# The one-hots of a quad: four comparisons with a scalar per partition and an accumulator written, in place of one comparison of two tensors

## The edit

Each tile of the quad gets a comparison of its own, of the window numbers WI with one value of REL per partition. Each comparison also adds 0.0 and writes the sum of its row to one column of a new tile HITS, which nothing reads. The last one raises s_oh.

```diff
+        HITS = sb("HITS", [128, OH_N * QT])
...
-                    e.tensor_tensor(OH[q % OH_N][0:p, 0:n, :], WI[0:p, 0:WIN].unsqueeze(1).to_broadcast([p, n, WIN]),
-                                    REL[0:p, t0:t0 + n].unsqueeze(2).to_broadcast([p, n, WIN]),
-                                    ALU.is_equal).then_inc(s_oh, 1)
+                    for k in range(n):
+                        ins = e.tensor_scalar(OH[q % OH_N][0:p, k, :], WI[0:p, 0:WIN], REL[0:p, t0 + k:t0 + k + 1], 0.0,
+                                              ALU.is_equal, ALU.add, accum_out=HITS[0:p, q % OH_N * QT + k:q % OH_N * QT + k + 1])
+                    ins.then_inc(s_oh, 1)
```

## The program it belongs to

```python
h = relu(layernorm(x))                                # [12500, 128]
C = 0.5 * (cos(edge_weight * pi / 10) + 1)            # [212500]
W = (ssp(edge_attr @ w1 + b1) @ w2 + b2) * C[:, None] # [212500, 128]
msg = (h @ lin1)[src] * W
agg = segment_sum(msg, dst, num_segments=12500)       # the part that the one-hots serve
out = x + (ssp(agg @ lin2 + lin2b) @ lin + linb)      # ssp(x) = softplus(x) - log 2
```

## Where the time went without the edit

| | before |
|---|---|
| median of 3 runs | 2723.28 us (2715.79 to 2726.92) |
| the profiled execution: own time / span | 2730.38 / 2728.4 us |
| granted clock, mean | 0.735 |
| PE busy | 1622.1 us (59%) |
| GpSimd busy | 1572.5 us (58%) |
| VectorE busy | 1083.1 us (40%), 3434 instructions |
| ScalarE busy | 891.1 us (33%) |

### Its profile

How to read it: one execution, slowest core, us unless ns; L and a number is a source line. 1 busy time by engine, 2 the same in 40 slices (tenths; PEclk the granted TensorE clock), 3 DMA queues, 4 the chain that set the end, 5 groups by cost and what they waited for, 6 DMA issues and landing times.

```text
span 2728.4 us, 44400 instructions
## 1 busy us (share of the span) xinstructions
PE 1622.1 (59%) x12854; PEld 1265.3 (46%) x12855; DVE 1083.1 (40%) x3434; ACT 891.1 (33%) x1524; POOL 1572.5 (58%) x1648
## 2 busy tenths in 40 slices
PE   1536666656565566555565665565655655656657
PEld 1524455534444454444454444454544444444546
DVE  1724444433343334333343333343433333433337
ACT  0525333322333232333232333223333322323335
POOL 7054666656656565666566566565665655655650
PEclk6767777777766777677677777677776677877769
DMA  4441222122222221222222222222222222221231
GB/s 149 142 157 46 62 63 70 52 66 63 66 64 67 64 72 54 70 63 63 67 61 64 68 61 70 67 59 61 71 58 67 64 65 65 59 67 56 67 86 29
DMA packets 114291, 190.00 MB, mean 70 GB/s; under 512 B 32762, under 2 KB 61645, under 8 KB 113921
## 3 DMA queue, kind: packets, MB, share of 16 engines
q0 software_dynamic: 52576, 107.73, 14.2%
q1 hardware_dynamic: 61473, 79.43, 9.8%
HBM read 174.23 MB, written 12.80 MB: 69 GB/s over the span
## 4 chain that ended last, share of the span: by engine, by line
SPq 38%; issue 35%; PE 16%; another core or an unknown queue 4%; DVE 3%; ACT 2%; DMA 2%; DVEq 0%; ACTq 0%
SPq L353 30%; SPq L349 6%; PE PW L715 5%; PE PA L728 5%; PE PX L698 3%; PE PW L712 2%; SPq L299 1%; DMA AT<-attr_t 1%; ACT XG L414 1%; DVE XG L601 1%; DMA XR<-x 1%; PE PF L754 0%; DVEq L575 0%; PE PX L659 0%
## 5 line engine op out<-in xcount | busy, mean ns | idle before, releaser
L392 POOL DMA_INDIRECT XG<-xp_scratch,IX x1587 | 1519.0, 957 | 1062.8 <-issue 490.2
L728 PE MATMUL PA<-OH,XG 128*64 128x64 f32 x6572 | 459.0, 248 | 554.8 <-issue 553.1
L449 ACT ACTIVATE TB<-PX 128x512 f32<-128x512 f32 x416 | 244.2, 587 | 1650.9 <-PE PX L698 930.7
L601 DVE SCALAR_TENSOR_TENSOR XG<-PW,CC,XG 128x128 f32<-128x128 f32 x1643 | 461.4, 343 | 544.9 <-remote 487.1
L728 PEld LDWEIGHTS PA<-OH,XG 128*64 128x64 f32 x6572 | 340.5, 155 | 663.0 <-issue 639.6
L715 PEld LDWEIGHTS PW<-W,TB 128*128 128x128 f32 x3322 | 593.5, 251 | 30.7 <-issue 0.3
L715 PE MATMUL PW<-W,TB 128*128 128x128 f32 x3322 | 579.1, 332 | 0.0
L698 PE MATMUL PX<-AT,W 51*128 51x256 f32 x1662 | 360.6, 570 | 240.2 <-DMA AT<-attr_t 192.5
L571 DVE SCALAR_TENSOR_TENSOR TB<-PX,TB 128x512 f32<-128x512 f32 x416 | 284.6, 685 | 454.8 <-ACT TB L453 263.7
L698 PEld LDWEIGHTS PX<-AT,W 51*128 51x128 f32 x1662 | 208.7, 270 | 319.0 <-DMA AT<-attr_t 210.4
L712 PE MATMUL PW<-BPB,ones 128*128 128x512 bf16 x416 | 208.7, 502 | 165.1 <-DVE XG L601 143.4
(11 more groups left out here) (77 smaller groups left out, 487.1 us busy)
## 6 DMA issues: line engine op xcount, KB each, us to landing
AT<-attr_t SPq DMA_DIRECT2D x206, 200.0 KB
HT<-xp_scratch SPq DMA_DIRECT2D x2304, 0.5 KB
XG<-xp_scratch,IX POOLq DMA_INDIRECT x1587
AG<-zero SPq DMA_DIRECT2D x1, 6400.0 KB
xp_scratch<-XG SPq DMA_DIRECT2D x24, 256.0 KB, 2.1
XR<-x SPq DMA_DIRECT2D x24, 256.0 KB
out<-XR SPq DMA_DIRECT2D x24, 256.0 KB
AG<-x SPq DMA_DIRECT2D x11, 512.0 KB
```

The costliest lines, as they stand in the source:

```text
L392: e.indirect_dma_start(XG[q % XG_N][0:p, k * D:(k + 1) * D], None, xp, bass.IndirectOffsetOnAxis(ap=IX[0:p, t0 + k:t0 + k + 1], axis=0)).t ...
L449: e.activation(T[:, 0:w], PX[q % X1_N][:, 0:w], ACT.Abs).then_inc(s_ab, 1)
L601: ins = e.scalar_tensor_tensor(out=G, in0=PW[q % 2][0:p, k * D:(k + 1) * D], scalar=CC[0:p, t0 + k:t0 + k + 1], in1=G, op0=ALU.mult, op1=A ...
L728: ins = e.matmul(sums(q)[f:f + D // 2, :], rows(q, k)[0:p, f:f + D // 2], OH[q % OH_N][0:p, k, :], start=(k == 0), stop=(k == n - 1))
```

## Expected

The prediction took SyncE's queue to pace most quads. To 2723 us it added about 20 exposed at SyncE's waits and 5 at the end, 2748, lowered to 2742 for fewer attribute waits; range 2714 to 2795.

## On the chip

The edit cost 3.1% of the run time.

The changed kernel takes 2807.03 us (median of 9 runs, 2795.74 to 2819.52), against 2722.81 us for the kernel before (10 runs). The ratio is 1.031, with a 95% interval of 1.0292 to 1.0328: 84 us slower.

What follows compares the result with a forecast made beforehand.

Steps and rivals of the forecast that it cites:

- SyncE's queue paces most quads: SyncE's queue of hand-fetched rows: its two lines hold 30% and 6% of the span; PE waits 192.5 us for attributes.
- The four new instructions take 0.80 us per quad: VectorE's four comparisons per quad: 0.20 us estimated for each, 0.38 us more per quad than before.
- 160 were forecast: VectorE's added time over the kernel: 0.38 us per quad times 416, about 160 us.
- Most hides: VectorE's longer comparison fills existing waits, such as 5.57 us before L601; VectorE waited 487.1 us there in all.
- four quads' worth at each of 13 waits of SyncE, 20 us: SyncE's 13 waits for PE's accumulations, 91.5 us: 0.38 us for four quads exposed in each, about 20 us.
- 5 us at the end: Last 130 us or so, without hand-fetched rows: exposed share of some 30 quads, at most 11 us, counted as 5.
- its 25 us: Whole kernel: exposed 20 us at SyncE's waits and 5 us at the end, taking 2723 to 2748 us.
- SyncE's queue sets the pace: Strongest counter-case: VectorE's lag only shortens its waits, time stays at 2722 us; chance 0.38 for within 0.5%.

## Review

### Why the prediction was wrong

The main cause: the change puts eight VectorE instructions where there was one, 2,906 more in the kernel. Their number, and not their time, costs the 84 us, mostly by way of SyncE's queue, which paces the kernel. Seven memsets of one element ahead of the untouched comparison take only 50.8 us of VectorE in all, and cost 3.05%, as much as the change does (3.1% on one chip, 3.3% on the other). One additional comparison that keeps VectorE busy for 188 us more (1271.5 against 1083.1) costs nothing (ratio 0.9985, interval 0.9966 to 1.0004).

Point by point, what the prediction said and what the runs showed:

- *SyncE's queue paces most quads.* Right. With its 2,304 fetches of a single row made as 576 DMAs of four rows and without the register loads (which takes wrong rows for 18 of 1661 tiles), the kernel took 0.9358 of the time, and PE's wait for the attributes was gone.
- *The four new instructions take 0.80 us per quad, 0.38 us more than the 417 ns of before.* The 0.80 us was met from the first comparison's start to the products' start. It should have been set against the same distance before, 0.33 us, not against one instruction's duration: 0.47 us more. VectorE's busy time rose by 184 us, where 160 were forecast. In number it was wrong: the trace has eight instructions, four of 274 ns and four reads of the accumulator of 83 ns. The Trainium skill, "VectorE: DVE Perf Modes", section "Two Vector instructions with no wait between them", says of an operation that also writes out its accumulator that it "is two instructions"; the trace agrees, with 1661 DVE_READ_ACCUMULATOR.
- *Most hides, and what is exposed is four quads' worth at each of 13 waits of SyncE, 20 us, and 5 us at the end.* This is the step that failed. The cost was looked for in VectorE's time alone, priced by how much of it meets a wait. About the same added time in one instruction (the longer comparison) cost nothing that could be measured, and what cost 84 us, the number of instructions, was no term of the sum. That the forecast had the direction right is luck: its 25 us were for a time that costs nothing. The 5 us also rest on a misreading, of little weight: the last row DMA starts at 2649 us, 79 us before the end and not 130.
- *SyncE's queue sets the pace, so the time of another engine changes little.* The second half doesn't follow for instructions. SyncE's own steps got slower: the mean distance of two of its row DMAs (those under 3 us) went from 0.992 to 1.051 us, which over 2,304 rows is 136 us. From the first to the last of them it took 2514 us in place of 2431, 83 us more, which is the loss. PE's wait for the attributes rose by 105 us (192.5 to 297.4). With seven memsets it was 300.1 us. With SyncE's fetches thinned out, the change costs 0.8% in place of 3.3%.

A tempting reading of the two traces was wrong too. Ahead of the products of each odd quad VectorE hardly ever waits, and the change adds 0.47 us there; times 208 pairs that is 98 us, close to the measured 84. With all comparisons of the pair moved ahead of the even quad's products, nothing was left in that place, and the kernel was still 1.6% slower than before. With one more comparison of two tensors in that place (0.81 us from its start to the products, against 0.80 with the change), it wasn't slower at all. Of the rivals, the kind of instruction is out: the old two-tensor comparison cut into four costs 2.3%, the scalar one in four without an accumulator 1.9%. So are slower gathers: GpSimd's took 945 ns on average, against 957 before. TensorE's clock is none either: its mean granted share fell from 0.735 to 0.723, but PE was busy for 1586.6 us against 1622.1, and the matmuls on the attributes took 564 ns on average against 570.

Where the added instructions cost can be read from SyncE's steps. The traces have stretches in which the steps of SyncE follow each other at about 0.70 us or a multiple of it, and PE's matmuls do too, with no wait shown. Between its first and its last row DMA SyncE spent 1425 us in such steps before and 1595 us with the change; its quick steps took 787 and 801 us, and the rest, mostly waits, fell from 219 to 118. Together that is the 83 us. In later runs on two chips, where the kernel before takes 2% longer, the slow steps were 1452 us with the longer comparison and 1641 us with seven memsets. The stretches end with GpSimd's gathers: before the change there are 189 bursts of gathers (less than 0.6 us apart), and SyncE was in a slow step 1 us after the end of the burst in 87% of them, and 2 us after it in 1%.

What stays open is why more VectorE instructions lengthen these stretches. The fetch of instructions would be one candidate: the packets of the queue that brings them to the engines other than PE rose from 137 to 160. The traces speak against it. Bursts of gathers with no instruction packet of any engine from 1.5 us before to 1.5 us after them (49 before, 50 with the change) have as many slow steps as the others: 7.4 us of them in each burst before the change (all bursts: 7.3) and 8.1 us with it (all: 8.1). No run tests it by an edit. The Trainium skill, "Runtime: NRT & Kernel Launch", section "Instruction fetch mechanics", calls the cost of moving on to the next block of instructions "mostly hidden"; these bursts agree with that. Nor is the price proportional: one added instruction per quad cost nothing, three about 2%, seven 3%. And place matters: of the 3.1 to 3.3% with eight comparisons and reads per quad, half went when they stood together ahead of the even quad.

### What to carry to other kernels

Where one engine's queue of many small DMAs paces the kernel, count the instructions of the other engines as well as their busy time: here cutting one comparison of 417 ns into four cost 2.3%, and adding a whole comparison of 550 ns cost nothing. An operation that also writes out its accumulator counts as two instructions. And test a sum that fits before believing it: here 208 exposed gaps of 0.47 us matched the loss, and one kernel with the time but without the instructions, and one with the instructions but without the time, took it apart.

### What was not expected of the hardware

- 2,912 memsets of one element per partition fill 50.8 us of VectorE, and make the kernel 3.05% slower (about 80 us); a single additional operation of 384 elements per quad does not make it slower.
- SyncE and PE slow down together while GpSimd gathers. In such a stretch SyncE needs 0.70 us for each step where it otherwise issues a whole row DMA each 0.41 us, and PE, with no wait shown in its way, loads weights 0.7 us apart. VectorE's comparisons of one quad, once they run, start 0.20 us apart in these stretches as outside them.
- Making 2,304 row DMAs of SyncE, with their register loads, into 576 DMAs of the same bytes in all without these loads made the kernel 6.4% faster.
